# Graph network on one core: edge offsets read eight at a time, a store moved to ScalarE's queue, a batch chain cut in seven

## The diff under test

Three edits. SyncE reads the edge offsets of four groups (two each) with one call into eight registers, in passes 0 and 2, where it read each by itself. The rows of pass 0 are stored from ScalarE's queue, at lag 10 and ahead of the normalisation of its step, no longer from SyncE's at lag 12. The batch chain of pass 2 is cut into seven steps, one per group of the next batch, with one link less at the start of it; the last two batches are finished after the loop, and the column stores move from lag 11 to lag 20.

```diff
-        STORE_LAG = [12, 12, None, None, 12, None, None]
+        STORE_LAG = [None, 12, None, None, 12, None, None]
...
+            STARTS = 4
+            starts = []
...
                     if p == 0 or p in DROW_PASSES:
+                        if g % STARTS == 0:
+                            many = e0_row[0:1, g * K:min(g + STARTS, NG) * K]
+                            starts[:] = nc.values_load_multi_w_load_instructions(many, engines=(mybir.EngineType.SP,), min_val=0, max_val=E)[1]
                         for k in range(K):
-                            e0 = sp.value_load(e0_row[0:1, cut(g * K + k, 1)], min_val=0, max_val=E)
+                            e0 = starts[g % STARTS * K + k]
...
-            run_steps(act, [(6, normed0), (1, copy_T(0)), (4, sd(0, var0_done, sda, mva, sd0_done)), (8, sd_out(0)), (9, normed(0, r_slot))])
+            run_steps(act, [(6, normed0), (1, copy_T(0)), (4, sd(0, var0_done, sda, mva, sd0_done)), (8, sd_out(0)), (10, store_of(act, 0)), (9, normed(0, r_slot))])
...
-            run_steps(act, [(5, edge_tanh), (4, gelu), (3, xdT_copy), (2, gT_copy), (11, dinv_column)])
+            run_steps(act, [(5, edge_tanh), (4, gelu), (3, xdT_copy), (2, gT_copy), (20, dinv_column)])
...
+            def factor_step(g0, w, step):
                 part = deg[:, g0 % (2 * RING):g0 % (2 * RING) + w, :, :]
                 nt_a, nt_d, nt_y = (newt[:, q, 0:w, :] for q in range(3))
+                to = dinv_tab[:, g0:g0 + w, :]
+                if step == 0:
+                    dve.wait_ge(deg_done.sem, deg_done.at(2, g0 + w - 1))
+                    link(nc.vector.tensor_tensor(out=nt_a, in0=part[:, :, :, 1], in1=part[:, :, :, 2], op=ALU.add))
+                    link(nc.vector.tensor_tensor(out=nt_a, in0=part[:, :, :, 0], in1=nt_a, op=ALU.add))
...
+                elif step < 3 + NEWTON:
                     link(nc.vector.tensor_tensor(out=nt_a, in0=nt_y, in1=nt_y, op=ALU.mult))
...
+            STEPS = 4 + NEWTON
+            assert STEPS < RING
+
+            def factors(g, u, n):
+                if g >= RING and u < STEPS:
+                    factor_step(g // RING * RING - RING, RING, u)
+
+            def last_factors():
+                g0 = (NG - 1) // RING * RING
+                for step in range((NG - 1) % RING + 1, STEPS):
+                    factor_step(g0 - RING, RING, step)
+                for step in range(STEPS):
+                    factor_step(g0, NG - g0, step)
...
                             (7, edge_low), (10, factors)])
+            last_factors()
             dve.wait_ge(col_ready, BATCHES)
```

More of the change, by code:

```diff
@@ L932, in dinv_column @@
             def dinv_column(g, u, n):
[L934 to L939, removed]
-            run_steps(act, [(5, edge_tanh), (4, gelu), (3, xdT_copy), (2, gT_copy), (11, dinv_column)])
+                if u == RING - 1 or g == NG - 1:
+                    b = g // RING
+                    act.wait_ge(col_ready, b + 1)
+                    for j in range(J):
+                        act.dma_start(x2w[b * RING * GN:(g + 1) * GN, D:D + 1].rearrange("(g p j) w -> p j g w", p=P, j=J)[:, j],
+                                      dinv_tab[:, b * RING:g + 1, j:j + 1], allow_slow_non_contiguous=True).then_inc(col_out, 16)
+            run_steps(act, [(5, edge_tanh), (4, gelu), (3, xdT_copy), (2, gT_copy), (20, dinv_column)])
             act.wait_ge(dinv_ready, 1)
@@ new lines, in factor_step @@
+                to = dinv_tab[:, g0:g0 + w, :]
[3 more added lines that the diff above has]
+                    link(nc.vector.tensor_tensor(out=nt_a, in0=part[:, :, :, 0], in1=nt_a, op=ALU.add))
+                elif step == 1:
+                    nc.vector.tensor_scalar(inv_c[:, 0:w, :], part[:, :, J:J + K, PARTS], 1.0, None, ALU.max)
+                    link(nc.vector.tensor_tensor(out=nt_d, in0=nt_a, in1=base_tab[:, g0:g0 + w, :], op=ALU.add))
+                    link(nc.vector.reciprocal(inv_c[:, 0:w, :], inv_c[:, 0:w, :]))
+                elif step == 2:
+                    nc.vector.scalar_tensor_tensor(out=simw_tab[:, g0:g0 + w, :], in0=inv_c[:, 0:w, :], scalar=0.5,
+                                                   in1=rec_tab[:, g0:g0 + w, :, 2].bitcast(f32), op0=ALU.mult, op1=ALU.mult)
+                    link(nc.vector.tensor_scalar(nt_a.bitcast(i32), nt_d.bitcast(i32), 1, None, ALU.arith_shift_right))
+                    link(nc.vector.tensor_scalar(nt_y.bitcast(i32), nt_a.bitcast(i32), -1.0, float(0x5f3759df), ALU.mult, ALU.add))
+                elif step < 3 + NEWTON:
@@ L1296, in factors @@
                     link(nc.vector.tensor_tensor(out=nt_a, in0=nt_y, in1=nt_y, op=ALU.mult))
                     link(nc.vector.scalar_tensor_tensor(out=nt_a, in0=nt_a, scalar=-0.5, in1=nt_d, op0=ALU.mult, op1=ALU.mult))
-                    link(nc.vector.scalar_tensor_tensor(out=to if step == NEWTON - 1 else nt_y, in0=nt_a, scalar=1.5,
+                    link(nc.vector.scalar_tensor_tensor(out=to if step == 2 + NEWTON else nt_y, in0=nt_a, scalar=1.5,
                                                         in1=nt_y, op0=ALU.add, op1=ALU.mult))
-                nc.vector.tensor_tensor(out=ew_tab[:, g0:g + 1, :], in0=ew_tab[:, g0:g + 1, :], in1=to[:, :, J:J + K], op=ALU.mult)
@@ L1301, in factors @@
-                nc.vector.tensor_tensor(out=dinv2_tab[:, g0:g + 1, :], in0=to[:, :, 0:J], in1=to[:, :, 0:J], op=ALU.mult).then_inc(col_ready, 1)
+                else:
+                    nc.vector.tensor_tensor(out=ew_tab[:, g0:g0 + w, :], in0=ew_tab[:, g0:g0 + w, :], in1=to[:, :, J:J + K], op=ALU.mult)
+                    nc.vector.tensor_tensor(out=dinv2_tab[:, g0:g0 + w, :], in0=to[:, :, 0:J], in1=to[:, :, 0:J], op=ALU.mult).then_inc(col_ready, 1)
+            STEPS = 4 + NEWTON
+            assert STEPS < RING
```

## The program it belongs to

```python
x = _layernorm(x + _L0_gnn_ref(...))   # relational messages: x @ w_self.T + segment_sum(xr[edge_type, src]), own layer norm
x = _layernorm(x + _L1_gnn_ref(...))   # relu((x + segment_sum(x[src], dst)) @ W + b)
x = _layernorm(x + _L2_gnn_ref(...))   # learned edge weights, degree-normalised convolution:
    # h = gelu(concat(x[row], x[col]) @ mlp_w1 + mlp_b1); edge_weight = sigmoid(h @ mlp_w2 + mlp_b2)
    # deg = segment_sum(ew_f, col_f); dinv = where(deg > 0, rsqrt(deg), 0)
    # norm = dinv[row_f] * ew_f * dinv[col_f]; out = segment_sum((x @ conv_w)[row_f] * norm, col_f) + conv_b
x = _layernorm(x + _L3_gnn_ref(...))   # two rounds of x = 0.5 * x + 0.5 * weighted mean of x[src] over dst
```

## Baseline

| | before |
|---|---|
| PE busy | 2659.7 us (85%) |
| DVE busy | 2288.4 us (73%) |
| ACT busy | 1490.0 us (48%) |
| POOL busy | 1918.9 us (61%) |
| PE L1475 (pass 0, transposes of x), idle before | 182.3 us, released by DMA xa<-in_x_dram |
| POOL L791 (pass 0, times gamma), idle before | 222.9 us, mostly released by ACT hx L903 |
| share of the chain that ended last | PE 24%, DMA 12%, ACT 10%, DVE 4% |

### Its profile

The page is one execution under the profiler, slowest core; times in us unless marked ns, Lnnn a source line. Parts: engine busy times, 40 slices in busy tenths (PEclk is TensorE's granted clock), DMA queues, the critical chain, the costliest instruction groups (busy, mean ns, idle before and its releaser), DMA issues.

```text
span 3120.5 us, 66250 instructions
## 1 busy us (share of the span) xinstructions
PE 2659.7 (85%) x18991; PEld 2311.5 (74%) x18991; DVE 2288.4 (73%) x9800; ACT 1490.0 (48%) x4143; POOL 1918.9 (61%) x1950
## 2 busy tenths in 40 slices
PE   6999999766777776999899999969999788878888
PEld 5898998655566555888766766758888687878887
DVE  7999996376676766888777777668888544557776
ACT  0111110166666665777743333349999211125555
POOL 5545553166666666777574545437776677757776
PEclk9999999888777787999988989789999899999999
DMA  3333332244444444999777777737776788977775
GB/s 91 87 85 88 91 94 58 60 111 116 114 116 116 112 117 140 250 251 249 218 177 157 155 149 156 141 81 209 205 204 187 245 264 272 287 238 213 212 207 180
DMA packets 632849, 507.42 MB, mean 163 GB/s; under 512 B 152106, under 2 KB 605122, under 8 KB 632469
## 3 DMA queue, kind: packets, MB, share of 16 engines
q1 hardware_dynamic: 469660, 339.59, 37.9%
q0 software_dynamic: 48192, 98.93, 15.2%
q10 hardware_dynamic: 114617, 64.43, 7.0%
HBM read 308.85 MB, written 193.82 MB: 161 GB/s over the span
## 4 chain that ended last, share of the span: by engine, by line
PE 24%; DMA 12%; ACT 10%; DVE 4%; issue 4%; POOL 4%; SPq 1%; ACTq 1%; POOLq 0%; DVEq 0%
DMA xh<-hx 8%; ACT o L877 4%; PE bank L1531 4%; POOL G L816 4%; ACT r L951 3%; PE bank L1510 3%; PE bank L1458 3%; PE bank L1464 2%; PE bank L1443 2%; PE bank L1539 2%; DMA G<-h,rec_tab 2%; PE bank L1547 2%; PE bank L1540 2%; PE bank L1439 1%; ACT yT L894 1%
## 5 line engine op out<-in xcount | busy, mean ns | idle before, releaser
L816 POOL DMA_INDIRECT G<-x,rec_tab x786 | 753.0, 958 | 424.1 <-issue 205.6
L1383 PE MATMUL bank<-w_rel,xm 128*128 128x128 f32 x3920 | 494.8, 282 | 0.0
L1443 PE MATMUL bank<-G,S 128*128 128x128 f32 x3144 | 487.7, 278 | 0.0
L1383 PEld LDWEIGHTS bank<-w_rel,xm 128*128 128x128 f32 x3920 | 457.2, 193 | 13.2
L1443 PEld LDWEIGHTS bank<-G,S 128*128 128x128 f32 x3144 | 423.1, 196 | 0.0
L877 ACT ACTIVATE o<-r,nbb,rsb 128x128 f32<-128x128 f32 x786 | 327.8, 481 | 21.8 <-DMA x2w<-o 18.9
L816 POOL DMA_INDIRECT G<-x2w,rec_tab x262 | 257.3, 982 | 124.1 <-issue 76.5
L894 ACT ACTIVATE yT<-bank 128x384 f32<-128x384 f32 x393 | 215.1, 547 | 245.8 <-PE bank L1475 147.8
L816 POOL DMA_INDIRECT G<-h,rec_tab x262 | 247.2, 944 | 97.0 <-issue 66.5
L1023 DVE SCALAR_TENSOR_TENSOR xm<-typ_bc,bank 128x512 f32<-128x512 bf16 x490 | 296.1, 668 | 0.0
L727 POOL DMA_INDIRECT gat<-in_x_dram,src_c x196 | 210.9, 1076 | 111.8 <-PE bank L1371 51.8
(11 more groups left out here) (197 smaller groups left out, 6305.4 us busy)
## 6 DMA issues: line engine op xcount, KB each, us to landing
xa<-x SPq DMA_DIRECT2D x524, 192.0 KB
x<-o SPq DMA_DIRECT2D x393, 192.0 KB
h<-o ACTq DMA_DIRECT2D x131, 192.0 KB
xh<-hx SPq DMA_DIRECT2D x131, 192.0 KB, 4.2
xa<-xh SPq DMA_DIRECT2D x131, 192.0 KB
xa<-in_x_dram SPq DMA_DIRECT2D x130, 192.0 KB
out_dram<-o ACTq DMA_DIRECT2D x130, 192.0 KB
G<-msg SPq DMA_DIRECT2D x262, 64.0 KB
```

The costliest lines, as they stand in the source:

```text
L816: pool.indirect_dma_start(G[:, u, k, 0:W if p == 4 else D], None, ps["gather"], bass.IndirectOffsetOnAxis(ap=rec_tab[:, g, k, 0:1], axis=0 ...
L1383: ins = nc.tensor.matmul(to, xm[:, b % 2, r_, c * MC:(c + 1) * MC], w_rel[:, r_ * D:(r_ + 1) * D], start=False, stop=(r_ == R - 1))
L1443: ins = nc.tensor.matmul(bj(u % 4)[:, j, :], tile_S(u, k)[:, j, :], G[:, u, k, 0:D], start=False, stop=(k == K - 1))
```

## On the chip

New time over old: 0.9554, so faster.

The kernel after takes 2967.36 us (median of 4 runs, 2951.13 to 2976.19) against 3103.52 us before (4 runs, 3100.32 to 3108.95): ratio 0.9554, 95% interval 0.9509 to 0.9598. The two traces exaggerate that: the profiled execution of before took 3122.28 us, longer than all four runs, that of after 2951.13 us, the fastest of its four. They differ by 171 us, the medians by 136.

What follows compares the result with a forecast made beforehand. The prediction took SyncE's queue to bound the first layer's pass, with ScalarE the limit after the change. From 3104 us it took 125 us for that pass and 20 us for the edge-weight pass: 2959, say 2960 us, between 2915 and 3015.

Steps and rivals of the forecast that it cites:

- SyncE sets the pace of the first pass: First layer's pass: SyncE's queue, not an engine, sets the pace; TensorE waits 182.3 us for x rows issued too late.
- The size of that gain, 125 us: First layer's pass: 0.95 us less per group, times 131 groups, 125 us less.
- about 1.6 us: SyncE in the first layer's pass: time per group taken off with most register reads, less a quarter of one longer read.
- one longer read: SyncE in the first layer's pass: the eight-value read, a quarter of it charged per group against the 1.6 us saved.
- ScalarE as the new limit at 3.5 to 3.6 us: First layer's pass: ScalarE takes the store, 3.1 + 0.4 = 3.5 us per group, with a little waiting 3.6.
- 20 us from the batch chain in seven steps: Edge-weight pass: of 33 us of TensorE waiting for edge weights, 20 us saved net, after some 5 us more at the end.
- in seven steps most of this goes: Edge-weight pass: most of TensorE's 33.2 us wait for edge weights behind a batch's chain on VectorE goes.

## Looking back

### Why the prediction was right, and which of its terms were wrong

The prediction said 2960 us, 2915 to 3015; the kernel took 2967.36 us, 0.956 of before. The main cause is the one it named: in the first layer's pass SyncE, which issues the loads, sets the pace, and the change takes work off SyncE: that pass went from 646.4 to 509.2 us. With the read of eight offsets and the store on ScalarE's queue alone, the batch chain untouched, it took 509.8 us, and the kernel with those two edits 0.960 of before. The store alone gave 0.982 and 580.7 us for the pass, the reads alone 0.983 and 585.3 us. That the total came so near is in part luck: the forecast was 125 us from that pass and 20 us from the batch chain; the traces show 137 us from the first, and the second is not shown.

- **SyncE sets the pace of the first pass: right.** TensorE's wait for x fell from 182.2 to 106.2 us. With the offsets read only once in that pass, so that every four groups load the same eight blocks of edges (as many transfers of the same size, most edges left out), the pass fell by another 47 us, from 509 to 462: SyncE was the limit before the change and, less so, after it.
- **The size of that gain, 125 us: near, 137 us in the traces, by luck.** SyncE was to fall to 2.4 us per group and ScalarE to become the limit at 3.5; SyncE fell only to 3.5 us and stayed the limit. Two things were mis-sized in SyncE's sum. The stretches with a read, 0.76 and 0.91 us, were taken off whole ("about 1.6 us"), but 0.19 and 0.34 us of them remain where no read is. And the read of eight was counted as "one longer read". In the trace it takes 2.6 us more than a stretch without a read (about 2.94 against 0.34 us, every fourth group), 0.33 us per offset where a single read takes 0.57 us (0.76 against 0.19 us). With 2 x 0.34 + 2 x 0.36 + 0.46 us for the five loads of a group and 0.63 us between them, 0.34 us ahead of the next and a quarter of 2.6 us, 3.5 us per group remain in the kernel after.
- **ScalarE as the new limit at 3.5 to 3.6 us: wrong.** The store was counted as 0.4 us of ScalarE's time. Its issue (0.37 us) runs under the square roots ahead of it, and with the offsets read only once in the pass a full round of ScalarE, the store in it, takes 3.1 us. A pace of 3.5 to 3.6 us came true, but it is SyncE's.
- **20 us from the batch chain in seven steps: not shown.** The third edit alone took 3105.84 us, 0.998 of before (0.996 to 1.0005). The mechanism was read correctly up to the wait: TensorE's wait for edge weights went from 33.2 to 3.1 us. The step that failed is "in seven steps most of this goes", taken as time saved. ScalarE's three column stores follow the same chain and hold ScalarE for some 64 us in all, and the wait came back as one for ScalarE's gelu output, 36.6 us where it had been 5.3. In the batch that was read in that trace, TensorE's granted clock then fell to 0.50 (1.2 GHz, where 1.00 is 2.4 GHz), and steps of 3.0 us took 5.1. One batch read in each trace cost 6.6 us beyond its steps of 3.0 us with the chain in one piece, and 6.8 us with it in seven.
- **The 30 us by which the edge-weight pass is shorter in the trace after** are no measure of the edit. The pass took 510.5 us before and 480.8 us there, but 506.9 us with the same code in this pass and the offsets of the first layer's pass read only once, and 503.4 us with the seven steps alone. The holes around the batches cost a different number of slow steps each, and the profiled execution of the kernel after was the fastest of four.

Two things stay open. The kernel with reads and store stands at 0.957 to 0.963 and that with all three edits at 0.951 to 0.960: the two ratios lie 14 us apart and the intervals overlap, so the steps may be worth something in that company, or nothing. And the two edits together took 128 us off the median where singly they took 51 and 49 us; the first pass shows 137 against 66 + 61 us in the traces. In that pass the mean granted clock is 0.78 before, 0.86 and 0.82 with one edit, 0.89 with both, so TensorE's clock, too, stood higher the shorter the pass was; that this makes the surplus was not tried.

### What to carry to other kernels

Where an engine waits for a load, look at the issuing queue's own rows: if its stretches are short and regular and it seems to wait for nothing, the queue may be the limit, and the time to be won is in register reads and in issues that another queue can carry. Here each edit that took such work off the queue shortened the pass. Price a batched read by its stretch in a trace, not as a single read: here eight in one cost more than half of eight singles. And before shortening a wait, see what else ends in the same hole; here the batch chain shared its hole with ScalarE's column stores, and taking it out alone was worth nothing clear of noise.

### What the runs showed of the hardware

One offset read into a register costs SyncE 0.57 us (0.76 against 0.19 us without a read), eight in one read 2.6 us (2.94 against 0.34), so the price grew with the number of values; whether the read or the register instructions that check the range of each value (two per offset in the program) take it was not separated.
The store took 0.58 us of SyncE's time per group (0.53 us of issue and 0.05 us ahead of it), and ScalarE's queue issued it nearly for nothing: 0.37 us, under activations that were running, in a round of 3.12 us. The Trainium skill (the same page, section "Issuing engines are not separate DMA queues") says that spreading DMAs over engines saves only the time to initiate them, usually small beside the DMA itself. The run with the store alone moved agrees on what is saved: 66 us of a 646 us pass, 0.50 us per group. Here, on the queue that set the pace, that was not small.

In a batch of the run with the seven steps alone, after TensorE had stood idle for 2.3 us while ScalarE issued its column stores, its granted clock was 0.50 and 0.55 in the next two steps and 1.00 in the one after; the two slow steps cost 2.1 and 2.2 us, each about as much as the stall itself.
